# First attention of a four-layer kernel: the twelve value products of a half are summed in three groups of four instead of four groups of three

## The chip, the cores and the metric

The kernel runs on one core of one Trainium2 chip. The metric is device time in microseconds (us) for one launch, which works through eight sequences of 1024 tokens; less is better.

## What is computed

The reference is four residual layers on x of shape (8, 1024, 256), each applied to a layer norm of its input: an attention "a", a feed-forward layer, an attention "b", and the same feed-forward layer again. The change lies in attention "a" alone. Cut to its core, with 8 heads of 32 channels and eleven offsets 0, 1, 2, 4, ..., 512 into the past:

```
sc   = einsum('bhsd,bhskd->bhsk', qh, kg) / sqrt(d)      # 11 scores per head and token
w    = softmax(where(valid, sc, -inf))
tele = einsum('bhsk,bhskd->bhsd', w, vg)                  # sum over offsets o of w_o * v[t - o]
conv = causal depthwise convolution of v, 7 taps
low  = einsum('bhsd,bhde->bhse', fq, kv) / (z[..., None] + 1e-06)
h    = (tele + conv + low)
return x + h @ Wo
```

`tele` is a sum of eleven products, and `low` adds a twelfth: twelve products per token and channel are to be added up.

## The kernel before

Sequences are worked one after the other in a loop. Within one, each engine has its program written out by hand, and semaphores tie the engines together. GpSimd (POOL), VectorE (DVE), ScalarE (ACT) and TensorE (PE) all work in order, so the order in which the calls stand is the schedule.

The part that matters is the value stage of `ripple`, once per sequence. It has two halves (`hf`) of 512 tokens, with channels on the partitions, so that one product is a tile of 128 x (2 x 512). The products of a sequence are counted here as u0 to u11 for the first half and u12 to u23 for the second. For each of them:

- TensorE spreads the softmax weights over the channels into one of two pairs of PSUM banks (`spread_weight`, L1500, two bf16 matmuls; for the last one of a half, the low-rank part, four f32 matmuls at L1495). A spread of product u waits until product u-2 has been made, since that frees its banks.
- VectorE multiplies the spread weight in PSUM by the shifted values in SBUF (`values`: L1066 and L1068 for the first four of a half, which also add a convolution tap, L1072 for seven, L1060 for the low-rank one) into `prods`, a ring of six buffers. It waits there until what was in the buffer has been consumed.
- The products of a group are added up into the last one of the group by GpSimd (L601), an addition of two SBUF tiles at a time. In the groups of `OWN_FIRST` VectorE makes the first addition itself (`own_add`, L1094).
- TensorE adds the group's result to the sum in PSUM by a product with the identity (`accumulate`, L1527, two f32 matmuls, which the profile shows as four records), and with that frees the last buffer. In the last group, TensorE also adds its last but one product so (L1521).

TensorE also adds the three convolution taps that no offset covers (`tap`, L1513), the four pieces of the low-rank numerator (`low`, L1468), turns the second half's weights (`weights_to_channels`, L1480), and multiplies the finished first half by the output matrix (`out_tokens`, L1375). What stands behind which spread is told by the two tables `between` in `ripple`.

At the end of the stage VectorE, behind product u22, adds the output of the first half to x (`residual`, L1135), takes its layer norm statistics (L919 to L925), makes product u23 (L1060) and the shift of the norm (L954). ScalarE then normalises (L649), copies the second half's sum out of PSUM (L736), and TensorE transposes the normalised tiles (L1356), with which the next layer begins.

Of the kernel before, what the change touches and what calls it, by code (L numbers as in the profile page):

```python
# [68 lines left out]

OWN_FIRST = (3, 5, 7)

def unit(n):

# [26 lines left out]

def pool_adds(group):

    return sum(1 if g in OWN_FIRST else 2 for g in range(min(group + 1, 7)))

def own_adds(group):
# [50 lines left out]
def build(nc, w, k, x_dram, out_dram):  # L159
# [4 lines left out]
    with ctx:  # L164
# [95 lines left out]
        NPROD = 6  # L260
# [122 lines left out]
        low_ready = sem("low_ready", 4)  # L383
        wbc_psum = sem("wbc_psum", 24)
        wv_prod = sem("wv_prod", 24)
        wv_pool = sem("wv_pool", pool_adds(7))
        wv_own = sem("wv_own", own_adds(7))
        wv_acc = sem("wv_acc", 8)
        hsumT_ready = sem("hsumT_ready", 4)
        wo_psum = sem("wo_psum", 4)  # L390

# [129 lines left out]
        def _(pool):  # L521
# [65 lines left out]

            def ripple(seq):
                for hf in range(2):
                    for g in range(4):  # L590
                        first = 1 if 4 * hf + g in OWN_FIRST else 0
                        if (hf, g) == (1, 3):
                            break
                        for a in range(first, 2):
                            u = 12 * hf + 3 * g + a + 1
                            pool.wait_ge(wv_prod, nth(seq, wv_prod, u + 1))
                            if a == 1 and first:
                                pool.wait_ge(wv_own, nth(seq, wv_own, own_adds(4 * hf + g)))
                            elif a == 1:
                                pool.wait_ge(wv_pool, nth(seq, wv_pool, pool_adds(4 * hf + g) - 1))  # L600
                            pool.tensor_tensor(prods[:, u % NPROD], prods[:, u % NPROD],  # L601
                                               prods[:, (u - 1) % NPROD], ALU.add)\
                                .then_inc(wv_pool, 1)
# [32 lines left out]
        def _(act):  # L636
# [66 lines left out]
            def ripple(seq):  # L703
                act.wait_ge(out_ready, nth(seq, out_ready, 4))
                elu_parts(seq)
                act.wait_ge(qk_summed, nth(seq, qk_summed, 10))

                act.wait_ge(out_stored, nth(seq, out_stored, 16))
                act.activation(sT, PS[:, 0], ACT.Copy).then_inc(sT_ready, 1)
                for t in range(T):  # L710
                    act.wait_ge(fkv_psum, nth(seq, fkv_psum, t + 1))
                    act.activation(fkv[:, t, :, 0:2 * P],
                                   PS[:, 4 + t % 4].rearrange("p (c n) -> p c n", c=NC), ACT.Copy)\
                        .then_inc(fkv_ready, 1)
# [12 lines left out]
                for n in range(1, 4):  # L727
                    low_out(seq, n)
                evacuate_w3T(seq, 1, 0)
                evacuate_w3T(seq, 1, 1)  # L730
                for hf in range(2):
                    if hf == 1:
                        normalise(seq, 1, xs, 0)
                    for c in range(NC):
                        act.wait_ge(wv_acc, nth(seq, wv_acc, 4 * hf + 4))
                        act.activation(hsumT[:, c, HALF * hf:HALF * hf + HALF], PS[:, sum_bank(hf) + c], ACT.Copy)\  # L736
                            .then_inc(hsumT_ready, 1)

# [174 lines left out]
        def _(dve):  # L913
# [43 lines left out]
            def ripple(seq):  # L957
# [85 lines left out]
                def values(hf, o):  # L1043
# [3 lines left out]
                    dve.wait_ge(wbc_psum, nth(seq, wbc_psum, u + 1))  # L1047
                    if u >= NPROD:
                        v = u - NPROD
                        if v % 3 == 2:  # L1050
                            dve.wait_ge(wv_acc, nth(seq, wv_acc, v // 3 + 1))
                        elif v % 3 == 1:
                            dve.wait_ge(wv_pool, nth(seq, wv_pool, pool_adds(v // 3)))
                        elif v // 3 not in OWN_FIRST:
                            dve.wait_ge(wv_pool, nth(seq, wv_pool, pool_adds(v // 3) - 1))
                    pair = 4 + 2 * (u % 2)
                    dst = prods[:, u % NPROD]
                    if o == LOW:
# [29 lines left out]

                def own_add(hf, o):

                    u, g = 12 * hf + o, o // 3
                    if o % 3 == 1 and 4 * hf + g in OWN_FIRST:
                        dve.wait_ge(wv_prod, nth(seq, wv_prod, u + 1))
                        dve.tensor_tensor(prods[:, u % NPROD], prods[:, u % NPROD], prods[:, (u - 1) % NPROD],  # L1094
                                          ALU.add).then_inc(wv_own, 1)
                        dve.wait_ge(wv_own, nth(seq, wv_own, own_adds(4 * hf + g)))

                soft_max(1)
                for o in range(NO + 1):
# [248 lines left out]
        def _(pe):  # L1348
# [54 lines left out]
            def ripple(seq):  # L1403
# [110 lines left out]
                                  start=(n == 0), stop=False)  # L1514

                def accumulate(hf, g):
                    u = 12 * hf + 3 * g + 2
                    if (hf, g) == (1, 3):
                        pe.wait_ge(wv_own, nth(seq, wv_own, own_adds(7)))
                        for c in range(NC):  # L1520
                            pe.matmul(PS[:, sum_bank(hf) + c], ident[:], prods[:, (u - 1) % NPROD, c],  # L1521
                                      start=False, stop=False)
                        pe.wait_ge(wv_prod, nth(seq, wv_prod, u + 1))
                    else:
                        pe.wait_ge(wv_pool, nth(seq, wv_pool, pool_adds(4 * hf + g)))
                    for c in range(NC):
                        last = pe.matmul(PS[:, sum_bank(hf) + c], ident[:], prods[:, u % NPROD, c], start=False, stop=(g == 3))  # L1527
                    last.then_inc(wv_acc, 1)

                def out_tokens(tp):  # L1530
# [10 lines left out]
                for p in range(5):  # L1541
# [4 lines left out]
                    if p == 2:  # L1546
# [2 lines left out]
                weights_to_channels(0, (0, 1))  # L1549
                scores_to_tokens(1)  # L1550
                between = {0: [(weights_to_channels, 0, (2,))], 1: [(low_z,)], 2: [(tap, 0, 0)], 3: [(low, 0)],
                           4: [(tap, 0, 1), (low, 1)], 6: [(accumulate, 0, 0), (low, 2)], 7: [(tap, 0, 2), (low, 3)],
                           8: [(accumulate, 0, 1)], 10: [(weights_to_channels, 1, (0, 1))],
                           11: [(accumulate, 0, 2), (weights_to_channels, 1, (2,))]}
                for o in range(NO + 1):
                    spread_weight(0, o)
                    for what, *which in between.get(o, ()):
                        what(*which)
                between = {0: [(tap, 1, 0)], 1: [(accumulate, 0, 3)], 2: [(tap, 1, 1)], 4: [(tap, 1, 2)],
                           5: [(accumulate, 1, 0)], 7: [(out_tokens, 0)], 8: [(accumulate, 1, 1)],  # L1560
                           9: [(out_tokens, 1)], 10: [(accumulate, 1, 2)]}
# [4 lines left out]
                accumulate(1, 3)  # L1566
# [234 lines left out]
```

## Time and profile before

| what | value |
|---|---|
| three runs | 2455.08, 2459.07, 2461.6 us |
| median | 2459.07 us |
| the profiled execution | 2457.17 us |
| its span from the first to the last instruction | 2455.4 us |
| mean granted TensorE clock, as a share of full speed | 0.939 |
| busy: TensorE, VectorE, ScalarE, GpSimd | 82%, 79%, 50%, 39% |

The profiled execution's own time is 1.8 us over its span. The value stage of the fifth sequence is the stretch shown below, from about 1296 to 1358 us of the span. In the timeline each row gives the start, the time from the first start to the last end of the instructions merged into it, the engine, the line, what is written and read, and how many records there are; in brackets stands how long the engine sat idle before it and what ended that.

### The profile page before, as it was taken

To read this page: it belongs to the slowest core of one execution; us is meant where nothing else is said; L and a number is where in the kernel's file an instruction comes from. 1 tells how busy PE (TensorE), PEld (TensorE's weight loads), DVE (VectorE), ACT (ScalarE), POOL (GpSimd) and SP (SyncE) were. 2 spreads that over 40 slices of the span, in tenths; PEclk is the share of its full clock that TensorE was granted. 3 is DMA by queue.
4 is the path that set the end of the run, shared out by engine and by line. 5 is a ranking of instruction groups with operands and counts; after the bars stand their busy time and mean duration, and the time that the engine had idled before them with its cause. 6 is when DMAs were issued, how large, how long until landed. Compare 5 with 4: busy or idle time off the path is not lost. (4 is left out here: it accounts for less than half of the span.)

```text
span 2455.4 us, 23528 instructions
## 1 busy us (share of the span) xinstructions
PE 2015.6 (82%) x7248; PEld 961.7 (39%) x7248; DVE 1940.3 (79%) x2558; ACT 1233.4 (50%) x1763; POOL 962.8 (39%) x534
## 2 busy tenths in 40 slices
PE   5787888978788787887888878888887878968888
PEld 2353243522445234352344523444243442524424
DVE  2868968689676996769977698777977779786896
ACT  4227842277323874148631586315853168432683
POOL 3333912348032570326604175040840419304292
PEclk9999989999899998998999999999999999999999
DMA  3002000020000300003000120002100021000200
GB/s 102 1 18 54 16 19 1 18 60 9 19 1 18 69 1 19 1 17 69 1 19 1 37 50 1 19 0 58 28 1 19 1 60 26 1 19 18 52 17 18
DMA packets 36228, 58.59 MB, mean 24 GB/s; under 512 B 7200, under 2 KB 26912, under 8 KB 36064
## 3 DMA queue, kind: packets, MB, share of 16 engines
q1 hardware_dynamic: 36064, 56.60, 9.2%
q8 instruction: 78, 1.28, 0.2%
q14 instruction: 86, 0.70, 0.1%
HBM read 14.64 MB, written 8.39 MB: 9 GB/s over the span
## 5 line engine op out<-in xcount | busy, mean ns | idle before, releaser
L616 POOL TENSOR_TENSOR arena<-arena 128x1024 f32<-128x1024 f32 x200 | 467.9, 2361 | 284.6 <-DVE arena L1267 263.2
L601 POOL TENSOR_TENSOR arena<-arena 128x1024 f32<-128x1024 f32 x96 | 227.7, 2376 | 696.5 <-DVE arena L1068 597.0
L1267 DVE TENSOR_TENSOR_SCAN arena<-PS,arena 128x1024 f32<-128x1024 f32 x144 | 321.3, 2272 | 5.9 <-issue 4.8
L1672 PE MATMUL PS<-arena,phasesum 128*32 128x512 f32 x832 | 304.5, 633 | 0.4 <-ACT arena L845 0.4
L1416 PE MATMUL PS<-arena,headsum 128*32 128x512 f32 x672 | 191.7, 659 | 93.1 <-DVE arena L970 93.1
L649 ACT ACTIVATE h<-xs,neg_mr,rstd 128x256 f32<-128x256 f32 x192 | 99.6, 589 | 318.3 <-DVE neg_mr L954 318.3
L1399 PE MATMUL PS<-arena,wqkv 128*128 128x512 f32 x432 | 215.7, 631 | 37.0 <-ACT arena L690 27.9
L970 DVE TENSOR_TENSOR arena<-arena 128x1024 f32<-128x1024 f32 x168 | 201.4, 1246 | 3.8
L804 ACT ACTIVATE PS<-arena,theta 128x1024 int32<-128x1024 f32 x128 | 142.8, 1116 | 96.1 <-DVE arena L1207 54.7
L1366 PE MATMUL PS<-hT,w_in_q 128*128 128x512 f32 x256 | 141.7, 700 | 45.5 <-ACT arena L814 45.5
L1072 DVE TENSOR_TENSOR arena<-PS,arena 128x1024 f32<-128x1024 f32 x112 | 134.0, 1221 | 49.4 <-PE PS L1500 38.4
L1577 PE MATMUL PS<-arena,wk 128*128 128x512 f32 x256 | 135.1, 677 | 26.9 <-DVE arena L1147 26.9
L1267 DVE TENSOR_TENSOR_SCAN arena<-PS,h 128x1024 f32<-128x1024 f32 x64 | 142.9, 2273 | 1.5 <-PE PS L1651 1.5
L1399 PEld LDWEIGHTS PS<-arena,wqkv 128*128 128x128 f32 x432 | 79.4, 196 | 159.8 <-issue 85.3
L1672 PEld LDWEIGHTS PS<-arena,phasesum 128*32 128x32 f32 x832 | 68.3, 115 | 184.8 <-issue 172.3
L582 POOL TENSOR_TENSOR veps<-mv,eps 128x4 f32<-128x4 f32 x48 | 9.6, 201 | 334.0 <-DVE mv L925 334.0
L1527 PE MATMUL PS<-arena,ident 128*128 128x512 f32 x256 | 122.2, 599 | 12.6 <-DVE arena L1060 11.3
L1416 PEld LDWEIGHTS PS<-arena,headsum 128*32 128x32 f32 x672 | 41.6, 115 | 221.3 <-DVE arena L970 155.3
L1375 PE MATMUL PS<-wr,arena 128*128 128x256 f32 x512 | 125.3, 401 | 0.0
L1500 PE MATMUL PS<-arena,spread 96*128 96x512 bf16 x352 | 105.0, 391 | 19.1 <-DVE arena L1068 11.6
L616 POOL TENSOR_TENSOR hT<-hT,arena 128x1024 f32<-128x1024 f32 x48 | 112.3, 2361 | 13.8 <-DVE hT L1267 13.8
L1144 DVE TENSOR_TENSOR arena<-hT 128x512 f32<-128x512 f32 x64 | 44.0, 688 | 92.5 <-ACT hT L656 92.5
(188 smaller groups left out, 4052.8 us busy)
## 6 DMA issues: line engine op xcount, KB each, us to landing
arena<-arena SPq DMA_DIRECT2D x256, 128.0 KB, 2.4
x_in<-in_x_dram SPq DMA_DIRECT2D x9, 1024.0 KB, 5.3
out_dram<-arena SPq DMA_DIRECT2D x8, 1024.0 KB, 4.8
wqkv<-in_Wqkv_dram SPq DMA_DIRECT2D x1, 768.0 KB, 6.8
kernelof<-const_kernelof_dram SPq DMA_DIRECT2D x1, 512.0 KB, 6.2
xs<-in_W_in_q_dram SPq DMA_DIRECT2D x1, 512.0 KB, 8.0
mask<-const_mask_dram SPq DMA_DIRECT2D x1, 384.0 KB, 6.1
arena<-const_spread_dram SPq DMA_DIRECT2D x1, 384.0 KB, 6.2
```

The lines of the kernel that those rows point to most:

```text
L601: pool.tensor_tensor(prods[:, u % NPROD], prods[:, u % NPROD], prods[:, (u - 1) % NPROD], ALU.add)\
L616: pool.tensor_tensor(g[:, part], g[:, part], qpT[:, q], ALU.mult).then_inc(done, 1)
L804: act.activation(whole, zdup[:, slot].rearrange("p (b n) -> p b n", b=2), ACT.Copy, scale=theta[:, n:n + 1]).then_inc(turn_rounded, 1)
L970: dve.tensor_tensor(prods[:, u % 4], qT[:, :, a:a + HALF], kT[:, :, b:b + HALF], ALU.mult).then_inc(qk_prod, 1)
L1072: dve.tensor_tensor(dst, PS[:, pair:pair + 2], vT[:, :, b:b + HALF], ALU.mult)\
L1267: dve.tensor_tensor_scan(g[:, a], flat, trig_ring[n % 3][:, a], 0.0, ALU.mult, ALU.add)\
L1366: last = pe.matmul(PS[:, bank], weight[:, c], src[:, c, a:a + HALF], start=(c == 0), stop=(c == NC - 1))
L1375: last = pe.matmul(PS[:, bank, C * t:C * t + C], src[:, c, a:a + P], weight[:, c, :], start=(c == 0), stop=(c == NC - 1))
L1399: last = pe.matmul(PS[:, 4 + n % 2], wqkv[:, c, col:col + P], hhT[:, c], start=(c == 0), stop=(c == NC - 1))
L1416: mm = pe.matmul(PS[32 * j:32 * j + 32, 0], headsum[:, s, c], prods[:, u % 4, c], start=(o < NJ and c == 0), stop=(o == last_o and c == NC ...
L1577: mm = pe.matmul(PS[:, 4 + 2 * hf + m], wk[:, c, P * m:P * m + P], xkT[:, c, HALF * hf:HALF * hf + HALF], start=(c == 0), stop=(c == NC - 1))
L1672: mm = pe.matmul(PS[a:a + 32, 6 + hf], phasesum[:], num_ring[n % NNUM][:, part, HALF * hf:HALF * hf + HALF], start=(mh == 0 and part == 0) ...
```

## The change

`OWN_FIRST` becomes (1, 3, 5), and a group has four products, so that a half has three groups:

- a group without an addition by VectorE gets three additions by GpSimd instead of two, one with it gets two instead of one. Over a sequence GpSimd makes 14 additions instead of 12;
- the last group, u20 to u23, has one addition by VectorE (u21), one by GpSimd (u22), and two sums by TensorE. Before it was u21 to u23, with one addition by VectorE (u22) and none by GpSimd;
- TensorE adds 6 group results instead of 8, and the extra product of the last group as before;
- VectorE still makes three additions, now at u5, u13 and u21 instead of u10, u16 and u22;
- the waits for a free buffer in `values`, and the two tables `between`, follow the new groups.

```diff
+NGROUP, GROUP = 3, 4
-OWN_FIRST = (3, 5, 7)
+OWN_FIRST = (1, 3, 5)
...
-    return sum(1 if g in OWN_FIRST else 2 for g in range(min(group + 1, 7)))
+    return sum(GROUP - 1 - (g in OWN_FIRST) - (g == 2 * NGROUP - 1) for g in range(group + 1))
...
-                    for g in range(4):
-                        first = 1 if 4 * hf + g in OWN_FIRST else 0
-                        if (hf, g) == (1, 3):
-                            break
-                        for a in range(first, 2):
-                            u = 12 * hf + 3 * g + a + 1
+                    for g in range(NGROUP):
+                        n = NGROUP * hf + g
+                        first = 1 if n in OWN_FIRST else 0
+                        adds = GROUP - 2 if n == 2 * NGROUP - 1 else GROUP - 1
+                        for a in range(first, adds):
+                            u = 12 * hf + GROUP * g + a + 1
...
-                        if v % 3 == 2:
-                            dve.wait_ge(wv_acc, nth(seq, wv_acc, v // 3 + 1))
-                        elif v % 3 == 1:
-                            dve.wait_ge(wv_pool, nth(seq, wv_pool, pool_adds(v // 3)))
-                        elif v // 3 not in OWN_FIRST:
-                            dve.wait_ge(wv_pool, nth(seq, wv_pool, pool_adds(v // 3) - 1))
+                        i = v % GROUP
+                        if i == GROUP - 1:
+                            dve.wait_ge(wv_acc, nth(seq, wv_acc, v // GROUP + 1))
+                        elif i > 0 or v // GROUP not in OWN_FIRST:
+                            dve.wait_ge(wv_pool, nth(seq, wv_pool, pool_adds(v // GROUP) - GROUP + 2 + i))
...
-                    if (hf, g) == (1, 3):
-                        pe.wait_ge(wv_own, nth(seq, wv_own, own_adds(7)))
+                    if (hf, g) == (1, NGROUP - 1):
+                        pe.wait_ge(wv_pool, nth(seq, wv_pool, pool_adds(2 * NGROUP - 1)))
...
-                           4: [(tap, 0, 1), (low, 1)], 6: [(accumulate, 0, 0), (low, 2)], 7: [(tap, 0, 2), (low, 3)],
-                           8: [(accumulate, 0, 1)], 10: [(weights_to_channels, 1, (0, 1))],
-                           11: [(accumulate, 0, 2), (weights_to_channels, 1, (2,))]}
+                           4: [(tap, 0, 1), (low, 1)], 6: [(tap, 0, 2), (low, 2)], 7: [(accumulate, 0, 0), (low, 3)],
+                           10: [(weights_to_channels, 1, (0, 1))],
+                           11: [(accumulate, 0, 1), (weights_to_channels, 1, (2,))]}
...
-                between = {0: [(tap, 1, 0)], 1: [(accumulate, 0, 3)], 2: [(tap, 1, 1)], 4: [(tap, 1, 2)],
-                           5: [(accumulate, 1, 0)], 7: [(out_tokens, 0)], 8: [(accumulate, 1, 1)],
-                           9: [(out_tokens, 1)], 10: [(accumulate, 1, 2)]}
+                between = {0: [(tap, 1, 0)], 2: [(tap, 1, 1)], 3: [(accumulate, 0, 2)], 5: [(tap, 1, 2)],
+                           7: [(accumulate, 1, 0)], 8: [(out_tokens, 0)], 10: [(out_tokens, 1)],
+                           11: [(accumulate, 1, 1)]}
```

How it moves instructions. First TensorE in the first half, from the spread of u6 on (L1500 a spread, L1513 a tap, L1527 the sum of a group, L1468 a piece of the low-rank numerator):

```order
-L1525 REGISTER_ALU
-L1527 MATMUL PS<-arena,ident 128x512 x2
+L1513 MATMUL PS<-arena,tap_w 128x512 x2
 L1468 MATMUL PS<-arena 128x512
 L1489 REGISTER_ALU
 L1500 MATMUL PS<-arena,spread 128x512 x2
-L1513 MATMUL PS<-arena,tap_w 128x512 x2
+L1525 ISA
+L1527 MATMUL PS<-arena,ident 128x512 x2
 L1467 REGISTER_ALU
 L1468 MATMUL PS<-arena 128x512
```

The first group's sum and the third tap trade places, and further down the half the sum behind the spread of u8 is gone.

Next VectorE at the end of the second half, before the change: product u21, product u22 (L1072), its addition (L1094), then the residual of the first half (L1135).

```order
L1072 TENSOR_TENSOR arena<-PS,arena 128x1024 [waits wbc_psum]
L1047 REGISTER_ALU
L1053 REGISTER_ALU [waits wbc_psum]
L1072 TENSOR_TENSOR arena<-PS,arena 128x1024 [waits wv_pool]
L1094 TENSOR_TENSOR arena<-arena 128x1024 [waits wv_prod]
L1096 REGISTER_ALU
L1135 TENSOR_TENSOR xs<-x_in,PS 128x512 [waits xh_ready,wo_psum,wv_own]
```

And the same place of the changed kernel, from product u21 on:

```order
L1072 TENSOR_TENSOR arena<-PS,arena 128x1024 [waits wv_acc]
L1094 TENSOR_TENSOR arena<-arena 128x1024 [waits wv_prod]
L1096 REGISTER_ALU
L1048 REGISTER_ALU [waits wv_own]
L1055 REGISTER_ALU [waits wbc_psum]
L1072 TENSOR_TENSOR arena<-PS,arena 128x1024 [waits wv_pool]
L1135 TENSOR_TENSOR xs<-x_in,PS 128x512 [waits xh_ready,wo_psum] x2
```

The addition now stands ahead of product u22 instead of behind it. Last, TensorE at the end of the stage in the changed kernel: the low-rank spread of u23 (L1495), the sum of group u16 to u19 (L1527), and the two sums of the last group (L1521, L1527).

```order
L1495 MATMUL PS<-arena,kernelof 128x256 [waits z_ready,wv_prod]
L1495 MATMUL PS<-arena,kernelof 128x256 x3
L1525 REGISTER_ALU
L1527 MATMUL PS<-arena,ident 128x512 [waits wv_pool]
L1527 MATMUL PS<-arena,ident 128x512
L1519 REGISTER_ALU
L1521 MATMUL PS<-arena,ident 128x512 [waits wv_pool]
L1521 MATMUL PS<-arena,ident 128x512
L1523 REGISTER_ALU
L1527 MATMUL PS<-arena,ident 128x512 [waits wv_prod]
```

Before, the group sum stood ahead of the low-rank spread, and L1521 waited for VectorE's addition (wv_own) instead of GpSimd's (wv_pool).

## Rows read from the trace of the kernel before

**Rows 1.** The page: busy time, share and records of each engine
```profile
PE 2015.6 (82%) x7248; PEld 961.7 (39%) x7248; DVE 1940.3 (79%) x2558; ACT 1233.4 (50%) x1763; POOL 962.8 (39%) x534
```

**Rows 2.** Stretches: busy time per engine and granted clock
```profile
core 0: us, PE busy (x) PEld busy (x) DVE busy (x) ACT busy (x) POOL busy (x), PEclk, DMA share, GB/s
1316.30:1356.00 39.70, 36.66 (x125) 18.72 (x123) 28.81 (x37) 5.09 (x9) 22.18 (x11) 1.00 0.00 1
...
1302.90:1307.30 4.40, 0.04 (x1) 0.00 (x0) 4.14 (x8) 0.52 (x1) 1.16 (x2) 0.98 0.00 0
1307.30:1310.60 3.30, 3.22 (x5) 1.48 (x6) 3.26 (x5) 0.60 (x1) 2.20 (x1) 0.50 0.00 0
```

**Rows 3.** Timeline of TensorE, spread of u7 to spread of u12
```profile
1316.36 0.60 PE L1500 MATMUL PS<-arena,spread 96*128 96x512 bf16 x2
...
1319.37 0.60 PE L1500 MATMUL PS<-arena,spread 96*128 96x512 bf16 x2
...
1321.52 1.03 PE L1500 MATMUL PS<-arena,spread 96*128 96x512 bf16 x4
1322.38 0.61 PE L1480 MATMUL PS<-ident_b,arena 128*96 128x128 bf16 x8
1323.52 1.99 PE L1495 MATMUL PS<-arena,kernelof 128*128 128x256 f32 x8 [0.52 <-DVE arena L1072]
1325.35 1.88 PE L1527 MATMUL PS<-arena,ident 128*128 128x512 f32 x4
1327.07 0.39 PE L1480 MATMUL PS<-ident_b,arena 128*96 128x128 bf16 x4
1327.29 0.60 PE L1500 MATMUL PS<-arena,spread 96*128 96x512 bf16 x2
```

**Rows 4.** Timeline of VectorE, same stretch and second half
```profile
1320.10 1.23 DVE L1072 TENSOR_TENSOR arena<-PS,arena 128x1024 f32<-128x1024 f32 x1 [1.79 <-PE PS L1500]
...
1330.74 0.75 DVE L1066 SCALAR_TENSOR_TENSOR arena<-PS,conv_a,arena 128x512 f32<-128x512 f32 x1 [1.32 <-PE PS L1500]
1331.41 0.74 DVE L1068 SCALAR_TENSOR_TENSOR arena<-PS,conv_a,arena 128x512 f32<-128x512 f32 x1
...
1337.54 1.22 DVE L1094 TENSOR_TENSOR arena<-arena 128x1024 f32<-128x1024 f32 x1
1338.97 3.49 DVE L1072 TENSOR_TENSOR arena<-PS,arena 128x1024 f32<-128x1024 f32 x3 [0.21 <-DVE arena L1094]
...
1347.47 1.23 DVE L1072 TENSOR_TENSOR arena<-PS,arena 128x1024 f32<-128x1024 f32 x1 [1.02 <-POOL arena L601]
1348.73 1.23 DVE L1094 TENSOR_TENSOR arena<-arena 128x1024 f32<-128x1024 f32 x1
1349.99 1.28 DVE L1135 TENSOR_TENSOR xs<-x_in,PS 128x512 f32<-128x512 f32 x2
```

**Rows 5.** Timeline of GpSimd, last additions of the stage
```profile
1340.36 7.10 POOL L601 TENSOR_TENSOR arena<-arena 128x1024 f32<-128x1024 f32 x3 [3.33 <-DVE arena L1072]
```

**Rows 6.** VectorE's tensor_tensor on SBUF beside a GpSimd addition
```profile
1301.52 2.39 POOL L601 TENSOR_TENSOR arena<-arena 128x1024 f32<-128x1024 f32 x1 [74.02 <-DVE arena L1068]
1301.74 2.29 DVE L988 TENSOR_TENSOR arena<-arena 128x96 f32<-128x96 f32 x1
...
L988 DVE TENSOR_TENSOR arena<-arena x32: 257/258/2285, 78.8 to 2199.1; 128x96 f32<-128x96 f32 x32
...
1206.24 2.35 POOL L616 TENSOR_TENSOR arena<-arena 128x1024 f32<-128x1024 f32 x1
1208.11 1.57 DVE L1271 TENSOR_TENSOR arena<-arena 128x1024 f32<-128x1024 f32 x1
```

**Rows 7.** Timeline of all engines at the end of the stage
```profile
1351.31 1.40 DVE L919 BATCH_NORM_STATS2 stats<-xs 128x6 f32<-128x256 f32 x4
...
1353.11 1.19 DVE L1060 TENSOR_TENSOR arena<-PS,arena 128x1024 f32<-128x1024 f32 x1
1354.36 1.98 PE L1527 MATMUL PS<-arena,ident 128*128 128x512 f32 x4 [1.42 <-DVE arena L1060]
```

More of the change, by code:

```diff
@@ L385, in build @@
         wv_prod = sem("wv_prod", 24)
-        wv_pool = sem("wv_pool", pool_adds(7))
-        wv_own = sem("wv_own", own_adds(7))
-        wv_acc = sem("wv_acc", 8)
+        wv_pool = sem("wv_pool", pool_adds(2 * NGROUP - 1))
+        wv_own = sem("wv_own", own_adds(2 * NGROUP - 1))
+        wv_acc = sem("wv_acc", 2 * NGROUP)
         hsumT_ready = sem("hsumT_ready", 4)
@@ L589, in ripple @@
                 for hf in range(2):
-                    for g in range(4):
-                        first = 1 if 4 * hf + g in OWN_FIRST else 0
-                        if (hf, g) == (1, 3):
-                            break
-                        for a in range(first, 2):
-                            u = 12 * hf + 3 * g + a + 1
+                    for g in range(NGROUP):
[4 more added lines that the diff above has]
+                            u = 12 * hf + GROUP * g + a + 1
                             pool.wait_ge(wv_prod, nth(seq, wv_prod, u + 1))
                             if a == 1 and first:
-                                pool.wait_ge(wv_own, nth(seq, wv_own, own_adds(4 * hf + g)))
-                            elif a == 1:
-                                pool.wait_ge(wv_pool, nth(seq, wv_pool, pool_adds(4 * hf + g) - 1))
+                                pool.wait_ge(wv_own, nth(seq, wv_own, own_adds(n)))
+                            elif a >= 1:
+                                pool.wait_ge(wv_pool, nth(seq, wv_pool, pool_adds(n) - adds + a))
                             pool.tensor_tensor(prods[:, u % NPROD], prods[:, u % NPROD],
@@ L734, in ripple @@
                     for c in range(NC):
-                        act.wait_ge(wv_acc, nth(seq, wv_acc, 4 * hf + 4))
+                        act.wait_ge(wv_acc, nth(seq, wv_acc, NGROUP * (hf + 1)))
                         act.activation(hsumT[:, c, HALF * hf:HALF * hf + HALF], PS[:, sum_bank(hf) + c], ACT.Copy)\
@@ L1089, in own_add @@
                 def own_add(hf, o):
-                    u, g = 12 * hf + o, o // 3
-                    if o % 3 == 1 and 4 * hf + g in OWN_FIRST:
+                    u, g = 12 * hf + o, NGROUP * hf + o // GROUP
+                    if o % GROUP == 1 and g in OWN_FIRST:
                         dve.wait_ge(wv_prod, nth(seq, wv_prod, u + 1))
@@ L1095, in own_add @@
                                           ALU.add).then_inc(wv_own, 1)
-                        dve.wait_ge(wv_own, nth(seq, wv_own, own_adds(4 * hf + g)))
+                        dve.wait_ge(wv_own, nth(seq, wv_own, own_adds(g)))
                 soft_max(1)
@@ L1516, in accumulate @@
                 def accumulate(hf, g):
[L1517 to L1519 removed]
+                    u = 12 * hf + GROUP * g + GROUP - 1
+                    if (hf, g) == (1, NGROUP - 1):
+                        pe.wait_ge(wv_pool, nth(seq, wv_pool, pool_adds(2 * NGROUP - 1)))
                         for c in range(NC):
@@ L1524, in accumulate @@
                     else:
-                        pe.wait_ge(wv_pool, nth(seq, wv_pool, pool_adds(4 * hf + g)))
+                        pe.wait_ge(wv_pool, nth(seq, wv_pool, pool_adds(NGROUP * hf + g)))
                     for c in range(NC):
-                        last = pe.matmul(PS[:, sum_bank(hf) + c], ident[:], prods[:, u % NPROD, c], start=False, stop=(g == 3))
+                        last = pe.matmul(PS[:, sum_bank(hf) + c], ident[:], prods[:, u % NPROD, c], start=False, stop=(g == NGROUP - 1))
                     last.then_inc(wv_acc, 1)
@@ L1565, in ripple @@
                         what(*which)
-                accumulate(1, 3)
+                accumulate(1, NGROUP - 1)
                 pe.wait_ge(hsumT_ready, nth(seq, hsumT_ready, 4))
```

## Prediction

> **What bounds the kernel now.** I read the page's busy shares first, then the table of stretches, then the timelines of single engines through the value stage of the fifth sequence. The page gives TensorE 82% and VectorE 79% of the span [rows 1], so neither is simply the limit; it has to be read by stage. From the spread of u7 to the end of the second half's work, TensorE is busy 36.66 of 39.70 us, VectorE 28.81, GpSimd 22.18 [rows 2]. So in this stretch TensorE leads and VectorE waits for it: 1.79 us ahead of u8 and 1.32 us ahead of u13, each time for a spread (L1500) [rows 4]. Taking work from TensorE here can pay. Two more things must be seen. Ahead of u22 VectorE waits 1.02 us for a GpSimd addition (L601), and the three additions that run there back to back take 7.10 us, 2.37 each [rows 4, 5]: GpSimd is close behind. And the stage ends on VectorE: TensorE's last sum starts 0.06 us after u23 (L1060) has ended at 1354.30, and it has sat idle for 1.42 us before that [rows 7]. What counts is thus how early VectorE gets through u22, the residual, the statistics and u23.
>
> **The change, part by part.**
>
> 1. TensorE loses two group sums a sequence. A sum is four records and occupies it for 1.72 us (1325.35 to 1327.07) [rows 3]. That is 3.44 us a sequence at most, 27.5 us over eight.
>
> 2. In the first half, the first sum and a tap trade places; both are four f32 records of 128x512, so the spread of u8 stays at 1319.37 [rows 3] and u8 at 1320.10 [rows 4]. VectorE's addition now follows u5. It costs 1.26 us from the product's start to its own (1347.47 to 1348.73) and 1.43 more to the next product (1337.54 to 1338.97), where products follow each other at 1.14 (3.49 for three, less 1.22, by two) [rows 4], so 1.55 extra; it fits in the 1.79 us that VectorE waited ahead of u8. GpSimd is idle at that moment, since its next addition (u6) needs this one. From there: u8 ends at 1321.33, and the spread of u10, which needs its banks, goes at 1321.39. A spread holds TensorE for 0.43 (two from 1321.52 to 1322.38) and the transposes behind it for some 0.65 [rows 3], so it is free at 1322.47. u9 ends then too (1320.10 and 1.14 and 1.23). The low-rank spread, at 1322.53, takes 1.83 (1323.52 to 1325.35), the sum 1.72, the transposes 0.22 (1327.07 to 1327.29) [rows 3], so the spread of u12 starts at 1322.53 + 1.83 + 1.72 + 0.22 = 1326.30 instead of 1327.29. Only 0.99 of 1.72 us arrives: the rest goes because the spread of u10 now waits for u8. Ahead of the stretch, the new third addition of the first group delays a small softmax step of VectorE, and the next step is no longer delayed by the addition for u4; I take the two as equal, and TensorE bounds there anyway.
>
> 3. In the second half, u13 starts at 1330.74 - 0.99 = 1329.75 [rows 4]. Now VectorE's addition stands between u13 and u14: it starts at the product's end, 1.41 later or a little less as pieces overlap (1330.74 to 1332.15 is the product's length; I take 1.38, so 1331.13), u14 starts 1.43 behind it (1332.56) and ends 1.41 later at 1333.97. GpSimd's chain for u6, u7, u9, u10, u11 starts at the latest when u6 ends with u7 just making u8's time, 1320.10 - 2.28 + 1.23 = 1319.05, and ends 0.08 and 5 x 2.37 later, at 1330.98, before 1331.13, so that addition finds GpSimd idle. From 1334.05 on (a product's end and 0.08) GpSimd has five additions in a row, for u14, u15, u17, u18 and u19: 5 x 2.37 = 11.85 us [rows 5], to 1345.90. When does VectorE reach its third addition, at u21? The group sum behind the spread of u19 waits for the second of the five, so it starts at 1334.05 + 4.74 + 0.06 = 1338.85; 1.72 for it, 0.43 for the spread of u20, as long as a sum again for the output product, and 0.60 until the spread of u21 is there: 1343.3. u21 starts 0.1 later, its addition 1.26 behind that: about 1344.7, well inside the fifth of the five.
>
> 4. The third addition reads two SBUF tiles while GpSimd is adding, and no row shows L1094 itself so. The nearest rows say what that costs. A small VectorE addition of two SBUF tiles (L988) takes 0.26 us in most of its 32 executions; where it starts 0.22 us into a GpSimd addition it takes 2.29 and ends at 1304.03, 0.12 after that one's end at 1303.91 [rows 6]. One of 1024 columns (L1271), started at 1208.11 beside a GpSimd multiplication that ends at 1208.59, ends at 1209.68, 1.09 later [rows 6]. So it waits for GpSimd's end and then needs 1.09. Bounds: nothing, if this form escapes (it would end at 1344.70 + 1.25 = 1345.95), or 2.37 more if it fell just behind a start. I take the 1.09 from the row of the same size: the addition ends at 1345.90 + 1.09 = 1346.99, so 1.04 us is lost. The Trainium skill (SBUF — State Buffer, Who interferes with whom) states that a VectorE instruction with two SBUF inputs contends with a GpSimd instruction that reads SBUF, and that whoever issues first holds the interface while the other fully blocks; the L988 row agrees. By it the third addition is blocked, and without it the sum would be the first rival's.
>
> 5. Behind it u22 starts 0.2 us later, at 1347.19, and the residual 1.14 behind that, at 1348.33 instead of 1349.99 [rows 4]. **The gain is 1.66 us a sequence.**
>
> 6. The tail. The addition for u22 is new on GpSimd; it runs from 1348.5 to 1350.85. Behind it on GpSimd's queue stands the reciprocal root of the norm, which needs statistics that come at about 1351.4, so nothing waits. On TensorE the sum at L1521 now waits for it; it would take from 1350.95 to 1352.7, and u23, at 1353.11 - 1.66 = 1351.45, ends at 1352.6. So the last sum starts 0.1 us late at most, and ScalarE, which first normalises for 2 us, hides that. The residual reads PSUM and one SBUF tile. The statistics (L919, four in 1.40 us [rows 7]) read one SBUF tile; no row shows them beside GpSimd. Bounds: nothing, or a wait to 1350.85 from 1349.65. I take nothing, by the products of L1072, which also have one SBUF input and take 1.22 to 1.23 us in the rows where GpSimd is adding (1340.36 to 1347.46) [rows 4, 5].
>
> **The sum.** 8 x 1.66 = 13.3 us. The profiled execution took 2457.17 us, so **2443.9 us, say 2444**. That execution lies 1.9 us under the median of the three runs; against the median it would be 2446.
>
> About 0.3% (7 us) is what a measurement of this kernel can tell from no change: a time under 2450 is faster, over 2464.5 slower.
>
> **The rivals.**
>
> *The third addition is not held up.* Then the residual comes 2.7 us earlier than before: 8 x 2.7 = 21.5, so 2436. For it: no row shows L1094 itself beside a GpSimd addition, and the moment rests on a walk of 30 us, so that the addition may miss GpSimd's. Against it: L988 and L1271 [rows 6]. 0.16.
>
> *The statistics are held up by the new last addition.* The first of four would end at 1350.85 + 0.27 instead of 1350.06, 1.05 us later, which leaves 0.6 us a sequence: 2457.2 - 4.9 = 2452, within 0.3%. For it: they fall right into the addition, where before GpSimd was idle. Against: one SBUF input, as the products. The Trainium skill (SBUF — State Buffer, Who interferes with whom) states that an instruction of VectorE with at most one SBUF input does not contend outside its two-port modes; the product rows agree, for the statistics no row does. 0.16, together with anything else that eats half of the gain.
>
> *Slower: TensorE's clock falls at the end of the stage.* With two sums fewer and one that waits for GpSimd, TensorE idles 2.7 us ahead of L1521 (from the group sum's end, walked to 1348.3, to 1351.0), where its last gap was 1.42 [rows 7]. Behind a gap of 4.40 us at 1302.90 the granted clock was 0.50, the 1.2 GHz level, for 3.30 us, with TensorE busy all through [rows 2]. One such stretch on the transposes and output products at the stage's end would cost 1.65 us and cancel the gain: 2457. Two of them, 6.6 us long, cost 3.3, and the change loses 1.64 us a sequence: 2457 + 13 = 2470. It decides from the point at which more than 3.3 us of that work run at the lower level. Against it: the gaps stay well short of the one that brought the fall, and the stretch up to 1356.00 had 1.00 granted [rows 2]. 0.05.
>
> That the change does not do what it says is no rival here: the order of instructions shows the sums gone; only the waits are open.
>
> **How the numbers follow.** The forecast has 0.60, the rivals 0.16, 0.16 and 0.05, and 0.03 is left for what I have not thought of, a third of it to each side. Faster: 0.60 + 0.16 + 0.01 = 0.77. Same: 0.16 + 0.01 = 0.17. Slower: 0.05 + 0.01 = 0.06. The range reaches from the first rival's time, less 2 us for the spread of the runs, to the second's: 2434 to 2453.
>
> **What would show it.** L1527 should come with 192 records instead of 256, L601's successor 112 times instead of 96. In the value stage the spread of u12 should come 1 us and the residual 1.7 us earlier, counted from the spread of u7. Two of three VectorE additions (L1094) should take 1.22 us and the third about 2.3. GpSimd should show five additions in a row, 11.8 us, and VectorE's waits for it should be gone. Wrong would be: all L1094 at 1.22, L919 over 0.43 us, or a granted clock of 0.50 behind the last sum.

## The result, and the profile after

| | before | changed |
|---|---|---|
| median of 20 runs each | 2455.64 us | 2448.78 us |
| lowest and highest | 2451.82, 2461.6 | 2443.7, 2455.79 |
| ratio to before, 95% interval | | 0.9971, 0.9961 to 0.9980 |
| span of the profiled execution | 2455.4 us | 2447.1 us |

The changed kernel is faster by 6.9 us or 0.29%, of 13.3 us that were forecast. Most steps came as written. But 3 of the 13.3 us were never there, and 5.3 were given back at a place that the prediction had named as a rival.

The fifth sequence starts 3.49 us earlier in the changed kernel's execution. Its stretch that answers to the one of before [rows 2] is taken from 1312.90, just ahead of its spread of u7 at 1312.99. The stretches of the changed kernel are these:

```profile
core 0: us, PE busy (x) PEld busy (x) DVE busy (x) ACT busy (x) POOL busy (x), PEclk, DMA share, GB/s
1345.60:1347.80 2.20, 0.23 (x1) 0.00 (x0) 2.17 (x6) 0.00 (x0) 2.19 (x1) 1.00 0.00 0
1348.50:1351.80 3.30, 3.30 (x6) 1.22 (x5) 1.15 (x2) 1.81 (x4) 1.18 (x2) 0.50 0.00 0
...
1312.90:1352.60 39.70, 34.98 (x116) 17.69 (x115) 29.36 (x37) 5.96 (x10) 27.01 (x13) 0.96 0.00 1
```

In the value stage TensorE is busy 34.98 us instead of 36.66 and GpSimd 27.01 instead of 22.18. But the granted clock over it is 0.96 instead of 1.00: for 3.30 us it was 0.50, the 1.2 GHz level, right behind a time in which TensorE did next to nothing.

TensorE's timeline of the changed kernel, for the same products as [rows 3]:

```profile
1316.00 1.03 PE L1500 MATMUL PS<-arena,spread 96*128 96x512 bf16 x4
1318.01 0.60 PE L1500 MATMUL PS<-arena,spread 96*128 96x512 bf16 x2 [0.98 <-DVE arena L1072]
1318.45 0.61 PE L1480 MATMUL PS<-ident_b,arena 128*96 128x128 bf16 x8
1319.13 1.99 PE L1495 MATMUL PS<-arena,kernelof 128*128 128x256 f32 x8
1320.96 1.88 PE L1527 MATMUL PS<-arena,ident 128*128 128x512 f32 x4
...
1322.90 0.60 PE L1500 MATMUL PS<-arena,spread 96*128 96x512 bf16 x2
```

The spreads of u8 and u9 go together at 1316.00, and the spread of u10 now waits 0.98 us for u8, as worked out. The stage of the fifth sequence (counted from its first masked score, L999, at 1296.16 before and 1292.67 after) has the spread of u12 at 31.13 before and 30.23 after: 0.90 us earlier, forecast 0.99.

VectorE's timeline of the second half, answering to [rows 4], and GpSimd's, answering to [rows 5]:

```profile
1326.36 0.75 DVE L1066 SCALAR_TENSOR_TENSOR arena<-PS,conv_a,arena 128x512 f32<-128x512 f32 x1 [1.32 <-PE PS L1500]
...
1327.80 1.23 DVE L1094 TENSOR_TENSOR arena<-arena 128x1024 f32<-128x1024 f32 x1
...
1341.61 2.24 DVE L1094 TENSOR_TENSOR arena<-arena 128x1024 f32<-128x1024 f32 x1
1344.06 1.22 DVE L1072 TENSOR_TENSOR arena<-PS,arena 128x1024 f32<-128x1024 f32 x1 [0.21 <-DVE arena L1094]
1345.20 1.27 DVE L1135 TENSOR_TENSOR xs<-x_in,PS 128x512 f32<-128x512 f32 x2
```

```profile
1330.81 11.96 POOL L602 TENSOR_TENSOR arena<-arena 128x1024 f32<-128x1024 f32 x5 [3.65 <-DVE arena L1068]
1345.44 2.35 POOL L602 TENSOR_TENSOR arena<-arena 128x1024 f32<-128x1024 f32 x1 [2.67 <-DVE arena L1072]
```

The addition behind u13 meets an idle GpSimd and takes 1.23 us. The one behind u21 starts at 1341.61 while GpSimd's five additions still run, to 1330.81 + 11.96 = 1342.77, and ends at 1343.85, 1.08 later: the 1.09 of the L1271 row [rows 6] within a hundredth. It is 1.08 in all eight sequences. All three additions of the stage over the eight sequences:

```profile
L1094 DVE TENSOR_TENSOR arena<-arena x24: 1224/1226/2245, 117.8 to 2235.8; 128x1024 f32<-128x1024 f32 x24
```

The statistics, beside GpSimd's last addition from 1345.44 to 1347.79, are not held up; the first row is the fifth sequence, the second the whole kernel:

```profile
1346.51 1.40 DVE L920 BATCH_NORM_STATS2 stats<-xs 128x6 f32<-128x256 f32 x4
...
L920 DVE BATCH_NORM_STATS2 stats<-xs x192: 408/409/430, 152.0 to 2413.4; 128x6 f32<-128x256 f32 x192
```

Last, the end of the stage in two sequences of the changed kernel, TensorE with ScalarE's copies (L737). First the fifth, where the clock fell:

```profile
1347.84 3.18 PE L1521 MATMUL PS<-arena,ident 128*128 128x512 f32 x4 [2.02 <-POOL arena L602]
...
1350.82 2.42 PE L1527 MATMUL PS<-arena,ident 128*128 128x512 f32 x4
1353.28 1.08 ACT L737 ACTIVATE arena<-PS 128x512 f32<-128x512 f32 x2 [1.21 <-PE PS L1527]
```

Then the third, with the same gap of 2.02 us and no fall:

```profile
753.08 1.98 PE L1521 MATMUL PS<-arena,ident 128*128 128x512 f32 x4 [2.02 <-POOL arena L602]
754.90 1.88 PE L1527 MATMUL PS<-arena,ident 128*128 128x512 f32 x4
```

The first sum takes 3.18 us instead of 1.98, and the copies start 3.79 us behind the end of u23 instead of 2.48 (as in all sequences of before). This table counts from the stage's start to the first product of the next layer (TensorE, L1577), by how long the clock was down about 11 us into the stage, which it is in every sequence of both kernels (the 4.40 us gap of [rows 2]):

| | before | changed |
|---|---|---|
| sequences with the early low stretch of 3.4 us | 66.11 to 66.25 (5 of 8) | 66.13 to 66.14 (4 of 8), each with a second low stretch at 55.7 to 56.0 |
| sequences with 6.8 us | 67.35 to 67.70 (3 of 8) | 65.79 to 66.26 (4 of 8), none with a second one |

Where no second low stretch comes, 1.4 us are gained; where it comes, 0.1. Over the eight sequences the stage up to the end of u23 gained 10.2 us (8 times 58.71 less 57.43), and the second low stretches took 5.3 back (4 times 1.33), which leaves 4.9. The other 3.4 of the 8.3 us between the two spans lie outside the stage. The remainder of a sequence, from there to the next stage, takes 231.8 to 234.0 us before and 230.3 to 234.0 after. In the changed kernel the two shortest (230.3 and 230.5) are those in which the clock is down least, 20.5 and 23.9 us, and the others have 30.7 or 34.1. But before, the same 30.7 us of low clock went with 231.8 as well as with 234.0, so this duration alone does not explain the remainder. All these counts are of one profiled execution of each kernel.

### The profile page after: what moved, and what is told of

Same layout as the page of the kernel before. It is cut to its first block and busy times, and to the rows that moved or that the text cites. A ratio compares the mean times of both kernels' runs of the same rounds, so it can differ in the third digit from the quotient of the medians.

```text
span 2447.1 us, 23560 instructions
## 1 busy us (share of the span) xinstructions
PE 1987.4 (81%) x7184; PEld 945.7 (39%) x7184; DVE 1944.9 (79%) x2558; ACT 1234.1 (50%) x1763; POOL 998.2 (41%) x550
## 5 line engine op out<-in xcount | busy, mean ns | idle before, releaser
L617 POOL TENSOR_TENSOR arena<-arena 128x1024 f32<-128x1024 f32 x200 | 468.1, 2365 | 284.1 <-DVE arena L1267 262.9
L602 POOL TENSOR_TENSOR arena<-arena 128x1024 f32<-128x1024 f32 x112 | 263.2, 2354 | 692.4 <-DVE arena L1068 618.9
L1072 DVE TENSOR_TENSOR arena<-PS,arena 128x1024 f32<-128x1024 f32 x112 | 133.3, 1220 | 34.1 <-PE PS L1500 24.4
L1577 PE MATMUL PS<-arena,wk 128*128 128x512 f32 x256 | 133.3, 670 | 27.2 <-DVE arena L1147 27.2
L1500 PE MATMUL PS<-arena,spread 96*128 96x512 bf16 x352 | 102.5, 392 | 29.3 <-DVE arena L1068 18.7
L1375 PE MATMUL PS<-wv,arena 128*128 128x256 f32 x512 | 115.7, 379 | 0.0
```

The costliest lines, as they stand in the source:

```text
L617: pool.tensor_tensor(g[:, part], g[:, part], qpT[:, q], ALU.mult).then_inc(done, 1)
L1072: dve.tensor_tensor(dst, PS[:, pair:pair + 2], vT[:, :, b:b + HALF], ALU.mult)\
L1375: last = pe.matmul(PS[:, bank, C * t:C * t + C], src[:, c, a:a + P], weight[:, c, :], start=(c == 0), stop=(c == NC - 1))
L1577: mm = pe.matmul(PS[:, 4 + 2 * hf + m], wk[:, c, P * m:P * m + P], xkT[:, c, HALF * hf:HALF * hf + HALF], start=(c == 0), stop=(c == NC - 1))
```

## The experiments

All are compared with the kernel before, run beside them on the same chip (2455.8 us for f1_fill_gap, f2_three_sums, f3_gap_before and f5_short_u19, 2454.7 for the others). Differences against the changed kernel's 2448.8, or between experiments of the two groups, are less certain: the kernel before itself differs by 1.1 us between the two groups. Two theories stood against each other: that the gap at L1521 lets TensorE's clock fall (clock theory), and that the sums are late merely because they wait for GpSimd. The others price the prediction's own steps.

**f1_fill_gap.** Idle work in the gap:

```diff
                     if (hf, g) == (1, NGROUP - 1):
+                        pe.wait_ge(wv_prod, nth(seq, wv_prod, 23))
+                        for c in range(NC):
+                            pe.matmul(PS[:, 4 + c], ident[:], vT[:, c, PAD:PAD + HALF], start=True, stop=True)
                         pe.wait_ge(wv_pool, nth(seq, wv_pool, pool_adds(2 * NGROUP - 1)))
```

> The changed kernel, with two idle products of 128x512 f32 (four records, results thrown away) on TensorE in the gap ahead of the last group's first sum (L1521). Clock theory: the gap of 2.02 us there lets TensorE's clock fall to 0.50 in four of eight sequences, which costs 1.3 us each time; with the gap mostly filled no sequence has it, and the time is about 5 us under the changed kernel's 2449: 2443.5. Rival (the last sums are late because they wait for GpSimd's addition, whatever the clock): unchanged, 2449.

Measured: 2442.82 us, ratio 0.9944 (0.9930 to 0.9957). TensorE, fifth sequence:

```profile
1342.64 1.88 PE L1521 MATMUL PS<-arena,ident 128*128 128x512 f32 x4
1344.84 1.98 PE L1524 MATMUL PS<-arena,ident 128*128 128x512 f32 x4 [0.32 <-POOL arena L602]
1346.66 1.88 PE L1530 MATMUL PS<-arena,ident 128*128 128x512 f32 x4
```

L1521 is the idle product here. The sum (L1524) still waits for GpSimd, but behind a gap of 0.32 us, and it takes 1.98 us. No sequence has a second low stretch, and the seven with the short early one take 64.6 to 64.8 us to the next layer instead of 66.1. From the end of u23 to the next layer it is 7.97 or 7.98 us in all eight sequences, as in all of before, where the changed kernel has 9.30 or 9.31 behind a fall. Work that does nothing makes the kernel 6 us faster: the fall behind the gap is what cost the time, and waiting alone does not explain it.

**f2_three_sums.** The gap removed instead of filled:

```diff
...
-                        adds = GROUP - 2 if n == 2 * NGROUP - 1 else GROUP - 1
+                        adds = first if n == 2 * NGROUP - 1 else GROUP - 1
...
-                        pe.wait_ge(wv_pool, nth(seq, wv_pool, pool_adds(2 * NGROUP - 1)))
+                        pe.wait_ge(wv_own, nth(seq, wv_own, own_adds(2 * NGROUP - 1)))
+                        for c in range(NC):
+                            pe.matmul(PS[:, sum_bank(hf) + c], ident[:], prods[:, (u - 2) % NPROD, c],
+                                      start=False, stop=False)
+                        pe.wait_ge(wv_prod, nth(seq, wv_prod, u))
```

> The changed kernel without GpSimd's addition for u22: TensorE adds u21, u22 and u23 of the last group in three products with the identity (one more than the changed kernel; GpSimd 13 additions instead of 14). Clock theory: TensorE no longer waits at L1521, its gap shrinks to some 0.4 us, no fall: 2443.5, as with the filled gap. Rival that GpSimd's total is the bound: also faster, but by less than 1 us, since the five additions ahead of the one at u21 stay as they are. Rival that the extra sum costs TensorE its 1.72 us: 2449 or more.

Measured: 2439.66 us, ratio 0.9936 (0.9922 to 0.9950). The last sum waits 0.28 us for u23, no second low stretch anywhere, 64.79 to 64.80 us in seven sequences: the same stage time as with the filled gap. The 3 us under f1_fill_gap lie in the remainder of the sequences (232.1 us in nearly all), so they are no merit of the stage.

**f3_gap_before.** The converse, in the kernel before: L1521 waits for the statistics.

```diff
                         pe.wait_ge(wv_own, nth(seq, wv_own, own_adds(7)))
+                        pe.wait_ge(mv_ready, nth(seq, mv_ready, 1))
```

> The kernel before with nothing but one wait more: TensorE's first sum of the last group (L1521) waits for the layer norm's statistics, which makes a gap of about 2.1 us where there was none, as GpSimd's addition does in the changed kernel. Clock theory: the clock falls at the stage's end in about half of the sequences, 4 x 1.3 us more: about 2461 against 2455.6. Rival: the last sum starts at most 0.5 us later, under ScalarE's normalising, so no more than 1 us in all: 2456.

Measured: 2463.74 us, ratio 1.0032 (1.0020 to 1.0044). The time is near what the clock theory gave, but for another reason, and the expectation failed at its point: the gap was there, 2.02 us long, and the clock did not fall in any of the eight sequences. The gap and the stretches of the fifth:

```profile
1356.81 1.98 PE L1522 MATMUL PS<-arena,ident 128*128 128x512 f32 x4 [2.02 <-DVE mv L925]
...
1354.80:1356.80 2.00, 0.00 (x0) 0.00 (x0) 1.93 (x11) 0.00 (x0) 0.00 (x0) 1.00 0.00 0
1357.00:1360.40 3.40, 3.40 (x8) 1.25 (x7) 1.02 (x2) 2.04 (x4) 1.05 (x2) 1.00 0.00 0
```

To the next layer the sequences take 66.43 to 66.47 us, 0.23 more than the comparable ones before, which is the later last sum. The remainder takes 233.5 to 234.1 us in all, where before five of seven took 232.4 or less. In six of these seven the clock is down for 34.1 us of the remainder, before in three; but two of those three remainders took 232.1 and 232.3 us, so this duration alone does not explain it. So a later end of the stage changed what comes behind it. That 1.5 us a sequence can come and go there is seen; why is not.

**f6_gap_early_before.** As the gap of the changed kernel lies at 53.2 to 55.2 us of the stage in the four sequences with a fall, and that of f3_gap_before at 55.2 to 57.2, the same was tried 2 us earlier in the kernel before, by a wait for the residual ahead of the low-rank spread of u23:

```diff
                         pe.wait_ge(z_ready, nth(seq, z_ready, 2))
+                        if hf == 1:
+                            pe.wait_ge(xs_ready, nth(seq, xs_ready, 2))
```

> The kernel before with one wait more: the low-rank spread of u23 on TensorE waits for the first half's residual (L1135), which puts a gap of 2.0 us at 53.1 to 55.1 us of the stage, where the changed kernel has its gap at L1521; in f3_gap_before it came at 55.0 to 57.1 and its profile shows no fall there. If such a gap at that place brings the fall: a stretch at 0.50 from about 55.7 on in some of the sequences, 1.3 us each, and 0.3 to 0.5 us in every sequence because the last sums come that much later: 2455.8 + 3 + 4 x 1.3 = 2464. Rival (the fall needs what only the changed kernel has): no stretch at 0.50 there, 2455.8 + 3 = 2459.

Measured: 2462.33 us, ratio 1.0027 (1.0015 to 1.0038). TensorE's timeline at the gap, fifth sequence:

```profile
1354.38 3.33 PE L1497 MATMUL PS<-arena,kernelof 128*128 128x256 f32 x8 [1.92 <-DVE xs L1135]
```

The two stretches on either side, with each engine's busy time and the granted clock:

```profile
1352.10:1354.10 2.00, 0.36 (x1) 0.00 (x0) 1.97 (x3) 0.00 (x0) 0.00 (x0) 1.00 0.00 0
1354.90:1358.10 3.20, 3.20 (x8) 2.37 (x7) 1.40 (x9) 0.00 (x0) 1.22 (x2) 0.50 0.00 0
```

Now all eight sequences have a second low stretch, at 55.4 to 56.0 us, and take 68.0 us to the next layer instead of 66.2. A gap of 2 us there brings the fall in a kernel whose GpSimd and VectorE programs are untouched; 2 us later it brought none. The stage costs 1.8 us a sequence against the comparable ones of before, 1.3 of it above the 0.5 us at most that had been expected of the later sums; the total is nevertheless only 7.6 us up, since none of the eight has the long early low stretch that three of before have, and the remainder takes 232.1 to 232.6 us in each.

**f5_short_u19.** The price of the held-up addition: GpSimd's addition for u19 shrinks to one column of each chunk, so this kernel leaves out nearly all of one addition and its result is wrong.

```diff
+                            n_cols = 1 if u == 19 else HALF
-                            pool.tensor_tensor(prods[:, u % NPROD], prods[:, u % NPROD],
-                                               prods[:, (u - 1) % NPROD], ALU.add)\
+                            pool.tensor_tensor(prods[:, u % NPROD, :, 0:n_cols], prods[:, u % NPROD, :, 0:n_cols],
+                                               prods[:, (u - 1) % NPROD, :, 0:n_cols], ALU.add)\
```

> The changed kernel with GpSimd's addition for u19 cut to one column of each chunk of 512 (so that the sum of its group is incomplete). Lock theory: VectorE's addition at u21 meets no GpSimd addition and takes 1.22 us instead of 2.24, the residual comes 1.0 us earlier: 8 us less than the changed kernel, 2441. Rival (TensorE sets the end of the stage, and the blocked addition lies beside it): 2449.

Measured: 2438.16 us, ratio 0.9919 (0.9905 to 0.9932), 10.6 us under the changed kernel. VectorE, fifth sequence:

```profile
1336.57 1.22 DVE L1095 TENSOR_TENSOR arena<-arena 128x1024 f32<-128x1024 f32 x1
1338.00 1.22 DVE L1073 TENSOR_TENSOR arena<-PS,arena 128x1024 f32<-128x1024 f32 x1 [0.21 <-DVE arena L1095]
1339.14 1.27 DVE L1136 TENSOR_TENSOR xs<-x_in,PS 128x512 f32<-128x512 f32 x2
```

The addition takes 1.22 us and the residual comes 51.51 us into the stage instead of 52.53: 1.02 us, the whole hold-up, lies on the path. That is 8.2 us of the 10.6. TensorE's gap ahead of L1521's successor is down to 1.0 us, since GpSimd's last addition comes that much sooner, and no sequence has a second low stretch. That is worth 5.3 us, more than the remaining 2.4; the seven remainders, together 3.2 us longer than the changed kernel's, take most of the difference back.

**f4_fill_u8.** One sum's worth of idle work back on TensorE:

```diff
                     spread_weight(0, o)
+                    if o == 8:
+                        for c in range(NC):
+                            pe.matmul(PS[:, 1], ident[:], vT[:, c, PAD:PAD + HALF], start=True, stop=True)
```

> The changed kernel with one idle sum put back: two products of 128x512 f32 into a free PSUM bank behind the spread of u8 of each half. If TensorE's time arrives as the prediction has it, u12 comes about 1 us later in the first half, and the second half is held back by up to 1.7 us more behind the spread of u20, of which the waiting for GpSimd's five additions hides about 1: in all 1 to 1.7 us a sequence, 2457 to 2462, so at or over the kernel before. If GpSimd's additions bound the stage throughout, it is hidden: 2449.

Measured: 2465.80 us, ratio 1.0041 (1.0027 to 1.0054), 4 us over the range that was expected. The idle sum went into the first half alone, since `between` is walked by a loop for each half and only the first was edited, so the second part of the expectation has no test. TensorE's removed 1.72 us are on the path with 1.04: the residual comes at 53.56 to 53.58 us in the sequences that compare, against 52.53. Five of eight sequences have a second low stretch, at 57.8 to 58.6, and those take 68.2 to 68.6 us to the next layer, where the three others take 65.8. But that is one second low stretch more than in the changed kernel. Of the 15.7 us between the two profiled executions 8.3 are the idle sum's (8 times 1.04), 2.6 are one second low stretch and one long early stretch more, and 4.8 lie outside the stage, unexplained. All five falls are in sequences with the long early low stretch, where the gap ahead of L1521 starts 55.3 to 55.7 us into the stage; in the three others it lies at 54.2 to 56.2 and brings nothing.

**f7_pool_u21 and f8_one_own.** A better arrangement: VectorE gives up the addition that GpSimd holds up, and TensorE makes a third sum in the last group. The diff is that of f7_pool_u21; f8_one_own has `OWN_FIRST = (1,)`.

```diff
-OWN_FIRST = (1, 3, 5)
+OWN_FIRST = (1, 3)
...
-                        adds = GROUP - 2 if n == 2 * NGROUP - 1 else GROUP - 1
+                        adds = GROUP - 3 if n == 2 * NGROUP - 1 else GROUP - 1
...
+                        for c in range(NC):
+                            pe.matmul(PS[:, sum_bank(hf) + c], ident[:], prods[:, (u - 2) % NPROD, c],
+                                      start=False, stop=False)
+                        pe.wait_ge(wv_prod, nth(seq, wv_prod, u))
```

> f2_three_sums with the addition for u21 given to GpSimd instead of VectorE (OWN_FIRST of two groups): VectorE loses the blocked addition of 2.24 us and its wait, and GpSimd makes six additions in a row. TensorE is then the last one at the stage's end: the group sum and three sums follow the low-rank spread without a gap and end about 1.0 us earlier than in f2_three_sums: 2439.7 - 8 = 2431.5. Rival (GpSimd's sixth addition ends too late, 2.4 us behind the fifth, so that all three sums wait for it): no gain or a loss against f2_three_sums, 2440 or more.

> f7_pool_u21 with the addition for u13 given to GpSimd as well (OWN_FIRST of one group). VectorE makes u14 1.4 us earlier, and GpSimd's additions for u6 to u21 run in a row without a pause behind u11: the chain of twelve ends about 1 us earlier than in f7_pool_u21: 2431.5 - 8 = 2423. Rival (GpSimd, now with 15 additions, is the bound for TensorE's sums): as f7_pool_u21 or slower, 2431 or more.

Measured: 2436.47 us, ratio 0.9922 (0.9909 to 0.9936), and 2436.84 us, ratio 0.9925 (0.9912 to 0.9939). In the stage both did what was expected in kind: to the next layer 63.87 us in five sequences of the first and 63.35 in four of the second, against 64.80. Of 7.4 us that f7_pool_u21 should so have gained over f2_three_sums 3.2 are left: three of its sequences have the longer early low stretch where f2_three_sums has one, which takes back 2.5, and its remainders are 1.9 us longer in all. The 2431.5 us that were expected were missed by 5. f8_one_own gains 0.5 us a sequence in the stage instead of 1, and nothing in all, against 2423 us expected. Its rival, that GpSimd with 15 additions holds up TensorE's sums, shows in the trace: the sum behind the spread of u19 waits 1.01 us for GpSimd, against 0.44 in the changed kernel. TensorE at the end of f7_pool_u21 shows what bounds that place now: the sums follow each other without a gap, and ScalarE's copies now wait for the last of them.

```profile
1338.37 1.88 PE L1531 MATMUL PS<-arena,ident 128*128 128x512 f32 x4
...
1340.09 1.88 PE L1521 MATMUL PS<-arena,ident 128*128 128x512 f32 x4
...
1341.81 1.88 PE L1525 MATMUL PS<-arena,ident 128*128 128x512 f32 x4
...
1343.52 1.88 PE L1531 MATMUL PS<-arena,ident 128*128 128x512 f32 x4
1345.44 1.09 ACT L737 ACTIVATE arena<-PS 128x512 f32<-128x512 f32 x2 [1.52 <-PE PS L1531]
```

f7_pool_u21 computes the reference's result and is faster than both kernels of the case: 18 us under the first (2454.7 beside it), some 12 under the changed one by medians.

## Why the prediction was half right

- **Steps 1 and 2, TensorE's sums:** right. 0.99 us forecast for the spread of u12, 0.90 measured, and f4_fill_u8 puts the price of one sum at 1.04 of its 1.72 us.
- **Step 3, the second half:** right in kind, too short by 0.3 us. GpSimd's five additions took 11.96 us and not 11.85, their start came 0.16 us behind u14 and not 0.08, and VectorE's addition started 1.44 and not 1.38 behind u13's start.
- **Step 4, the addition held up by GpSimd:** right, 1.09 us forecast behind GpSimd's end and 1.08 measured in all eight sequences; f5_short_u19 shows that this is worth 1.02 us a sequence. The rule on two SBUF inputs from the Trainium skill (SBUF — State Buffer, Who interferes with whom) holds here for a form that no row of before had shown.
- **Step 5, the residual:** 1.66 us forecast, 1.30 measured in the fifth sequence and 1.27 on the mean of eight. This is the mis-sized term: 3 us in all, most of it from step 3.
- **Step 6, the tail:** the failed step. The times were close (L1521 would start 2.7 us after the sum before; the gap was 2.02), and the statistics were not held up. The rule on one SBUF input in the Trainium skill (SBUF — State Buffer, Who interferes with whom) has it so too. One of the rows that the step leaned on does not bear on it: the product of 1.23 us at 1347.47 starts as GpSimd's additions end [rows 4, 5]; only the three of 3.49 us lie beside them. What failed is that the step counted only waiting, and had the new gap cost nothing. In four of eight sequences the clock fell behind it, 1.33 us each, 5.3 us in all. The third rival described this with a price of 1.65 us and a chance of 0.05, on the argument that the gap is well short of the 4.40 us one that brings a fall in before. That argument was wrong: f6_gap_early_before shows a fall in eight of eight sequences behind 1.92 to 1.94 us.
- The rival of a free addition is excluded by the rows, and so are held-up statistics. The second rival's chance of 0.16 was said to cover anything else that eats half of the gain as well, and this the clock did.

At the end of the stage 4.9 us were left of the 13.3. That the medians differ by 6.9 all the same is due to what lies outside the stage, which no step spoke of and whose shift stays unexplained: this part is luck.

|---|---|---|---|
| 41.6 to 42.3 us | 43.6 to 44.3 us, all ahead of 44.37 | 4 changed, 8 f6_gap_early_before | in all 12, at 44.37 us |
| 42.7 to 44.3 us | 44.7 to 46.3 us, so that 44.37 lies inside | 4 changed, 3 f4_fill_u8, 8 f3_gap_before | in none of 15 |
| 44.9 to 45.3 us | 46.9 to 47.3 us | 5 f4_fill_u8 | in all 5, at 47.79 us |

So the same 2 us of idling cost a fall when they lay whole between two of these moments, and none when one of the moments cut them in two. This separates all 32 without an exception, but it was read afterwards from four executions, and no run was made to test it. Length counts as well: gaps of 1.4 us or less brought no fall in any of 32 sequences (before, f1_fill_gap, f2_three_sums, f5_short_u19), though in five of before they lay whole between the same two moments.

## What to carry to other kernels

Before adding a GpSimd operation, list the VectorE instructions with two SBUF inputs in its reach, and count for each that starts inside it the time to GpSimd's end and then nearly its own length; one with an operand in PSUM was not held up here (three products in 3.49 us beside GpSimd). A wait put in front of TensorE costs more than its length if the clock falls behind it, so close gaps of 2 us by order (another sum there) before trusting an estimate below half a percent. Where a gap stays, look at where it lies against the falls that the granted clock already shows, and not only at its length. And when a change shows less than its stage gained, table the stage and the remainder for each sequence with the low stretches of the clock beside them.

## What the hardware showed unexpectedly

- TensorE's clock fell to 0.50 behind gaps of 1.92 to 2.02 us, not only behind 4.40, but in 17 of 32 sequences only. All 17 falls came 44.37 or 47.79 us behind the first fall of the sequence, wherever the gap ended.
- Idle matrix products in a gap of 2 us made the kernel 6 us faster (2442.8 us with, 2448.8 without).
- The remainder of a sequence, with the same instructions, took 230.3 to 234.0 us: one wait more at the end of the stage ahead of it, and all seven took 233.5 to 234.1, where five of seven had taken 232.4 or less (f3_gap_before).
